# Where the next head's projections stand in an attention loop: six pieces, one to a step, and two places for the keys

**Profile.** How to read it: one execution, slowest core, us unless ns; L and a number is a source line. 1 busy time by engine, 2 the same in 40 slices (tenths; PEclk the granted TensorE clock), 3 DMA queues, 4 the chain that set the end, 5 groups by cost and what they waited for, 6 DMA issues and landing times. The chain is left out here.

```text
span 2514.4 us, 38699 instructions
## 1 busy us (share of the span) xinstructions
PE 2124.7 (85%) x14446; PEld 1614.4 (64%) x14446; DVE 1605.2 (64%) x3166; ACT 1024.2 (41%) x1498; POOL 654.6 (26%) x475
## 2 busy tenths in 40 slices
PE   6889978998898998898898799889794996888784
PEld 5885547887776887777787677777583553333331
DVE  8996264677564767664777564677553324799964
ACT  1113125566344656343666343566430022144442
POOL 0000034100554100554100544200430000277763
PEclk9999989999999999899999999899997997898987
DMA  1101322777322767420787511677714300000001
GB/s 58 41 33 44 100 80 43 129 139 139 81 68 45 138 128 141 100 64 25 136 137 138 120 51 38 116 132 126 156 67 151 75 10 20 1 1 0 1 1 41
DMA packets 488150, 195.74 MB, mean 78 GB/s; under 512 B 441077, under 2 KB 457461, under 8 KB 487969
## 3 DMA queue, kind: packets, MB, share of 16 engines
q1 hardware_dynamic: 487969, 193.31, 36.0%
HBM read 62.94 MB, written 25.45 MB: 35 GB/s over the span
## 5 line engine op out<-in xcount | busy, mean ns | idle before, releaser
L667 PE MATMUL psum<-turned_probability_parts,values_high 125*128 125x125 bf16 x1600 | 296.5, 228 | 109.6 <-issue 52.7
L829 DVE CUSTOM_DVE_ANT_0 probabilities<-psum,counts 125x1250 f32<-125x1250 f32 x160 | 233.6, 1460 | 169.8 <-PE psum L669 169.0
L669 PE MATMUL psum<-turned_probability_parts,values_low 125*128 125x125 bf16 x1600 | 296.9, 228 | 0.0
L668 PE MATMUL psum<-turned_probability_parts,values_high 125*128 125x125 bf16 x1600 | 296.7, 228 | 0.0
L1348 ACT ACTIVATE probabilities<-probabilities,row_peaks 125x1250 f32<-125x1250 f32 x160 | 214.6, 1341 | 190.8 <-DVE row_peaks L833 189.3
L1513 DVE SCALAR_TENSOR_TENSOR probability_parts<-probabilities,row_masses,probability_parts 125x1250 bf16<-125x1250 f32 x160 | 243.8, 1524 | 18.1 <-ACT probability_parts L1358 16.4
L667 PEld LDWEIGHTS psum<-turned_probability_parts,values_high 125*128 125x128 bf16 x1600 | 164.2, 103 | 126.5 <-issue 119.9
L1875 POOL TENSOR_TENSOR logs_and_shifts<-logs_by_source,target_shifts_spread 125x1250 f32<-125x1250 f32 x80 | 207.9, 2615 | 126.5 <-ACT target_shifts_spread L2008 67.6
L1358 ACT ACTIVATE probability_parts<-probabilities,row_masses 125x1250 bf16<-125x1250 f32 x160 | 214.2, 1339 | 63.8 <-DVE row_masses L841 51.9
L2114 PE MATMUL psum<-probabilities_turned,values_and_ones 125*65 125x512 f32 (+1 forms) x480 | 200.1, 564 | 21.7 <-ACT probabilities_turned L2025 11.4
L667 PE MATMUL psum<-keys_high,queries_high 128*125 128x512 f32 (+1 forms) x480 | 186.4, 388 | 24.9 <-DVE row_peaks L829 19.8
(11 more groups left out here) (276 smaller groups left out, 4987.7 us busy)
## 6 DMA issues: line engine op xcount, KB each, us to landing
weight_stage<-in_L_gnn_m_w SPq DMA_DIRECT2D x32, 256.0 KB, 2.6
block_inputs_kept<-nodes SPq DMA_DIRECT2D x8, 896.0 KB
counts_kept<-counts_by_target_rows SPq DMA_DIRECT2D x10, 625.0 KB, 3.5
counts_by_target<-counts_kept SPq DMA_DIRECT2D x1, 6103.5 KB
logs_kept<-counts SPq DMA_DIRECT2D x1, 5468.8 KB
nodes<-block_inputs_kept SPq DMA_DIRECT2D x12, 448.0 KB
turned_probability_parts<-probability_parts SPq DMA_TRANSPOSE x320, 3.6
logs_by_source<-logs_kept SPq DMA_DIRECT2D x1, 4375.0 KB
```

The costliest lines, as they stand in the source:

```text
L667: pe.matmul(out, lh, rh, start=first, stop=False, skip_group_check=True)
L668: pe.matmul(out, lh, rl, start=False, stop=False, skip_group_check=True)
L669: return pe.matmul(out, ll, rh, start=False, stop=last, skip_group_check=True)
L829: dve.tensor_tensor_reduce(prob[0:TILE, T % 2, :], scores, fx.count_src[0:TILE, i, 0:NODES], scale, MASKED, ALU.add, ALU.max, p[:, 0:1]).t ...
```

**Old kernel.**

| what | value |
|---|---|
| median of 3 runs | 2524.13 us (2521.79 to 2526.44) |
| profiled execution, its own time | 2516.15 us |
| its span, first to last instruction | 2514.4 us |
| TensorE matmul busy | 2124.7 us, 85% |
| VectorE busy | 1605.2 us, 64% |
| ScalarE busy | 1024.2 us, 41% |
| GpSimd busy | 654.6 us, 26% |
| mean granted TensorE clock | 0.939 of full speed |

**Computes.**

```python
for i in range(NUM_BLOCKS):                       # 4
    y = cond_layer_norm(x, cond, s1_w[i], ...)
    q = (y @ wq[i] + bq[i]).reshape(N, H, Dh) * Dh ** -0.5      # H = 4 heads, Dh = 128
    k = (y @ wk[i] + bk[i]).reshape(N, H, Dh)
    v = (y @ wv[i] + bv[i]).reshape(N, H, Dh)
    scores = einsum('ehd,ehd->eh', q[src], k[dst])
    attn = segment_softmax(scores, src)
    x = x + segment_sum(attn[:, :, None] * v[dst], src).reshape(N, D) @ wo[i] + bo[i]
    y = cond_layer_norm(x, cond, s2_w[i], ...)
    x = x + relu(y @ m_w1[i] + m_b1[i]) @ m_w2[i] + m_b2[i]
```

**Modification.** The six pieces are cut as the scores are (512, 512 and 226 columns) and take their turn at steps 3, 5, 6, 8 and 9 of the running head and step 0 of the next, each after that step's scores and before the weighted values of three steps earlier. The order is keys 0, queries 0, keys 2, queries 1, keys 1, queries 2. The first and the last piece of the keys have a second place, used by odd heads. The weighted values of the last three steps of a head move into the next head's steps 0 to 2. ScalarE and VectorE follow the new order, weights come keys first, and GpSimd's clearing of the last partitions of the probability parts is done in the first block only. (`projection_of`, `keys_of` and `projected` pick a piece's kind, cut and place.)

```diff
-        PROJECTIONS = ((0, 0), (0, 1), (1, 0), (1, 1), (1, 2), (0, 2))
-        PROJ_CUTS = ((0, 500), (500, 1000), (1000, NODES))
-        CUT_TILES = (4, 8, TILES)
+        FIRST_PROJECTIONS = ((0, 0), (1, 0), (0, 1), (1, 1), (1, 2), (0, 2))
+        PROJECTIONS = ((1, 0), (0, 0), (1, 2), (0, 1), (1, 1), (0, 2))
+        NEXT_AT = {3: 0, 5: 1, 6: 2, 8: 3, 9: 4}
+        CUT_TILES = (5, 9, TILES)
...
-            return 7 if c in (0, 1, 5) else score_bank(h, 1) + c - 2
+            return score_bank(h, 1) if c == 4 else 7
...
+        def keys_of(h, cut):
+            if h % 2 == 1 and cut != 1:
+                return other_first if cut == 0 else other_last
+            return keys[cut]
...
+        def projection_at(h, i):
+            if i == 0 and h > 0:
+                return h, 5
+            return (h + 1, NEXT_AT[i]) if h < HEADS1 - 1 and i in NEXT_AT else None
...
 # GpSimd
-                pool.memset(parts[96:128], 0.0).then_inc(parts_clear, 1)
-                pool.wait_ge(parts_clear, 2 * b + 1)
+                if b == 0:
+                    pool.memset(parts[96:128], 0.0).then_inc(parts_clear, 1)
+                    pool.wait_ge(parts_clear, 1)
                 pool.memset(parts[:, :, :, TILE:128], 0.0).then_inc(parts_clear, 1)
...
-                        pool.wait_ge(proj_prod, 24 * b + 6 * h + 6)
+                        pool.wait_ge(proj_prod, 24 * b + 6 * h + (5 + k if h > 0 else 6))
...
 # TensorE, project(b, h, c)
+                else:
+                    if c < 2:
+                        pe.wait_ge(w_ready, 24 * b + 6 + 2 * h + 1 + c)
+                    if c == 4:
                         pe.wait_ge(scored, 40 * b + 10 * h - 1)
+                    else:
+                        pe.wait_ge(proj_low, 24 * b + 6 * h + min(c, 4))
...
 # TensorE
                     for i in range(TILES):
                         scores(h, i)
+                        if projection_at(h, i):
+                            project(b, *projection_at(h, i))
                         if i >= LAG:
                             weighted(h, i - LAG)
-                        if h < HEADS1 - 1 and i in (5, 8):
-                            project(b, h + 1, (int(i == 8),))
-                        if i == 0 and h > 0:
-                            weighted(h - 1, TILES - 2)
-                            project(b, h, (5,))
-                            weighted(h - 1, TILES - 1)
-                    if h < HEADS1 - 1:
-                        project(b, h + 1, (2, 3, 4))
-                        weighted(h, TILES - 3)
-                    else:
-                        for i in range(TILES - LAG, TILES):
-                            weighted(h, i)
+                        elif h > 0:
+                            weighted(h - 1, i - LAG + TILES)
+                for i in range(TILES - LAG, TILES):
+                    weighted(HEADS1 - 1, i)
...
 # ScalarE
                         if i >= 1:
                             high_part(h, i - 1)
+                        elif h > 0:
+                            high_part(h - 1, TILES - 1)
                         exponentials(h, i)
+                        if projection_at(h, i):
+                            projected_high(b, *projection_at(h, i))
                         if i >= LAG:
                             attend(h, i - LAG)
-                        if more and i in (6, 9):
-                            projected_high(b, h + 1, (int(i == 9),))
...
-                    high_part(h, TILES - 1)
-                    if more:
-                        projected_high(b, h + 1, (2, 3, 4))
-                        attend(h, TILES - 3)
...
 # VectorE
                         if i >= 1:
                             row_mass(dve, i - 1, T - 1)
+                            if projection_at(h, i - 1):
+                                projected_low(b, *projection_at(h, i - 1))
+                        elif h > 0:
+                            row_mass(dve, TILES - 1, T - 1)
+                            projected_low(b, *projection_at(h - 1, TILES - 1))
                         wait_apart(dve, fx, qk_done, T + 1)
...
                         row_scores(dve, psum[0:TILE, at:at + NODES], i, T, HDIM1 ** -0.5)
-                        if i == 0 and h > 0:
-                            projected_low(b, h, (5,))
                         if i >= 1:
                             low_part(h, i - 1)
-                        if more and i == 7:
-                            projected_low(b, h + 1, (0,))
+                        elif h > 0:
+                            low_part(h - 1, TILES - 1)
```

More of the change, by code:

```diff
@@ L689, in second_layer @@
         row_a = place("slot_a_bias_row", [128, DIM], F32)
-        attended = packer(nc, SLOT_A_AT)("attended_turned", [128, HEADS1 - 1, NODES], F32)
+        place = packer(nc, SLOT_A_AT)
+        attended = place("attended_turned", [128, HEADS1 - 1, NODES], F32)
+        other_first = [place(f"other_first_keys_{p}", [128, CUTS[0][1]], F32R) for p in ("high", "low")]
         place = packer(nc, SLOT_B_AT)
@@ L694, in second_layer @@
         place = packer(nc, SLOT_B_AT)
-        qk = [[place(f"{w}_{p}", [128, NODES], F32R) for p in ("high", "low")] for w in ("queries", "keys")]
+        queries = [place(f"queries_{p}", [128, NODES], F32R) for p in ("high", "low")]
+        keys = [[place(f"keys_{k}_{p}", [128, z - a], F32R) for p in ("high", "low")] for k, (a, z) in enumerate(CUTS)]
         place = packer(nc, VALUES_AT)
@@ L706, in second_layer @@
         pt = place("turned_probability_parts", [128, 2, 2 * TILES, 128], BF16)
-        parts = packer(nc, WORK_AT + TILES * DIM * 4)("probability_parts", [128, 2, 2 * TILES, 128], BF16)
+        place = packer(nc, WORK_AT + TILES * DIM * 4)
+        parts = place("probability_parts", [128, 2, 2 * TILES, 128], BF16)
+        other_last = [place(f"other_last_keys_{p}", [128, NODES - CUTS[2][0]], F32R) for p in ("high", "low")]
         early = packer(nc, HEADW_AT)("early_rows", [128, EARLY, DIM], F32)
@@ L815, in projection_bank, with projection_of, projected @@
                 return (3, 7)[c % 2]
-            return 7 if c in (0, 1, 5) else score_bank(h, 1) + c - 2
+            return score_bank(h, 1) if c == 4 else 7
+        def projection_of(h, c):
+            return (FIRST_PROJECTIONS if h == 0 else PROJECTIONS)[c]
+        def keys_of(h, cut):
+            if h % 2 == 1 and cut != 1:
+                return other_first if cut == 0 else other_last
+            return keys[cut]
+        def projected(h, c, part):
+            w, cut = projection_of(h, c)
+            return queries[part][:, CUTS[cut][0]:CUTS[cut][1]] if w == 0 else keys_of(h, cut)[part][:, :]
+        def projection_at(h, i):
+            if i == 0 and h > 0:
+                return h, 5
+            return (h + 1, NEXT_AT[i]) if h < HEADS1 - 1 and i in NEXT_AT else None
         def weighted_bank(h, i):
@@ L883, in block_inputs @@
                 for i in range(4):
-                    weight(b, 4 + i, head_of((wq, wk)[i % 2], b, i // 2))
+                    weight(b, 4 + i, head_of((wk, wq)[i % 2], b, i // 2))
                 for t0, t1_ in SPILLS:
@@ L906, in _ @@
                             k = 8 + 2 * h + (i == 8)
-                            weight(b, k, head_of((wq, wk)[k % 2], b, h + 2))
+                            weight(b, k, head_of((wk, wq)[k % 2], b, h + 2))
                         if h == HEADS1 - 2 and i in (5, 8):
@@ L1036, in between @@
                     for i in (0, 1):
-                        split(b, 4 + i, hw[:, 0, i], hw[:, 1, i])
+                        split(b, 4 + i, hw[:, 0, 1 - i], hw[:, 1, 1 - i])
                     pool.wait_ge(bias_loaded, 48 * b + 16)
@@ L1053, in _ @@
                 pool.wait_ge(v_low, 10 * b + 10)
-                pool.memset(parts[96:128], 0.0).then_inc(parts_clear, 1)
-                pool.wait_ge(parts_clear, 2 * b + 1)
+                if b == 0:
+                    pool.memset(parts[96:128], 0.0).then_inc(parts_clear, 1)
+                    pool.wait_ge(parts_clear, 1)
                 pool.memset(parts[:, :, :, TILE:128], 0.0).then_inc(parts_clear, 1)
+                pool.wait_ge(parts_clear, b + 2)
                 for h in range(HEADS1 - 1):
-                    if h == 0:
-                        pool.wait_ge(parts_clear, 2 * b + 2)
                     if h == 1:
@@ L1065, in _ @@
                         i = 6 + 2 * h + k
-                        pool.wait_ge(proj_prod, 24 * b + 6 * h + 6)
-                        split(b, i, hw[:, 0, i % 2], hw[:, 1, i % 2])
+                        pool.wait_ge(proj_prod, 24 * b + 6 * h + (5 + k if h > 0 else 6))
+                        split(b, i, hw[:, 0, 1 - k], hw[:, 1, 1 - k])
             between(LAYERS1 - 1)
@@ L1145, in value_rows, with project @@
                 rows_product(t, 4 + t % 2, wa, 24 * b + 2 if t == 0 else None).then_inc(v_prod, 1)
[L1147 to L1151, removed]
+            def project(b, h, c):
```

(68 more changed lines are left out.)

**Forecast.** TensorE was taken to set the pace of the first three heads. 44 us at 12 head boundaries plus 9 us from the clearing made 53 us; less 3 us for VectorE's waits, this gave 2474 us, range 2452 to 2499.

**Outcome.** New time over old: 0.9663, so faster.

The kernel after the change takes 2440.5 us (median, 2438.18 to 2442.59), the one before 2525.28 us beside it: a ratio of 0.9663, 95% interval 0.9643 to 0.9683, or 84.8 us less.

The account below looks back on a forecast made before the run.

Parts of the forecast that it names:

- What bounds it: In the second layer's attention TensorE sets the pace of the first three heads, busy 50.57 of 55.03 us in one.
- The cause of the wait at the next head's step 3: Three projections in a row at a head's end, 8.6 us without scores, starve the softmax; TensorE then waits 3.26 us.
- The net gain at a boundary, 3.7 us: At each of 12 head boundaries, idle time and slow matmuls saved less waits that stay: about 3.7 us, together 44 us.
- slow matmuls: Matmuls behind the long wait, at clock 0.97: about 1.5 us of a 55 us head, expected to go.
- a boundary wait: At the next head's first scores, TensorE still waits for the low part of the middle keys, 0.5 to 1 us.
- small waits: Waits elsewhere than at the next head's first scores, which may add 1 us.
- The clearing: GpSimd's 4.36 us clearing of the parts' last partitions goes in three of four blocks: about 3 us each, 9 us.
- The 3 us taken off for VectorE: VectorE needs 36 to 38 us a head and must keep close to TensorE; 3 us off for its own waits.
- The way to a slower time: Projection copies ahead of attended copies delay TensorE 1 us at each of 60 pieces: near 2531 us; slower has chance 0.05.

**Why the time fell further than predicted.**

The kernel took 2440.5 us instead of the 2474 predicted, below the range of 2452 to 2499: 84.8 us less than before, where 50 were forecast (53 less 3 taken off). The direction was right. The cause given for the wait was mostly not the one at work: the main cause of the gain is that the weighted values of a head's last two steps are carried over into the next head's steps 1 and 2, which alone makes the kernel before 40.8 us faster. And the sum was too small in two terms. Within attention the gain is 80.3 us: 54.0 in the twelve heads that follow another head, where 44 were forecast; 26.3 in the four heads that begin a block, where 9 were forecast; and the 3 us taken off.

- **What bounds it: right.** TensorE sets the pace of the first three heads of a block. After the change it idles 0.5 to 1.6 us in each of the eight second and third heads, which take 49.4 us on average, at full clock.
- **The cause of the wait at the next head's step 3: wrong.** The prediction said that three projections in a row, 8.6 us without scores, let VectorE and ScalarE run dry, and that spreading them removes the wait. With the three put back in a row in the kernel after, the time rose by only 12.5 us (5.4 us within attention) and the clock of the second and third heads stayed at full speed. With only the weighted values of a head's last two steps moved from the next head's step 0 to its steps 1 and 2, and all else as before, the time fell by 40.8 us by the medians (35 by the ratio, with an interval of 26 to 43). With the weighted values early again in the kernel after (and the first piece one step later), it took 2536.1 us, though the pieces stayed spread; with the first piece later alone it took 2460.2. Run in step 0, they hold up step 1's scores; VectorE makes step 0's low part only behind step 1's mask, and that part's transposing DMA has to land before the new head's first weighted values. From step 1's first scores to there it took 8.9 us, in which TensorE had 5.7 us of scores and nothing else to run, so it stood 3.3 us. Carrying them over is the largest single cause on either side: 40.8 us put in alone, 75.8 us taken out again (which adds two new waits in step 0), where taking out any other part costs 47.4 us or less. The diff showed this move, and the prediction didn't price it.
- **The net gain at a boundary, 3.7 us: too small.** 4.5 to 5.0 us of idle time and about 1.5 us of slow matmuls were read rightly, and 0.5 to 1 us of a boundary wait and 1 us of small waits were taken off. These terms leave 4.0 to 5.0 us, not 3.7. Measured over the eight second and third heads the gain is 5.6 us each: 3.8 us of idle time (4.6 before, 0.8 after) and 1.8 us of matmul time, since the mean clock is 1.00 in all eight instead of 0.97 in seven of them. The boundary wait is 0.36 us, and small waits of 0.3 to 1.2 us show in four heads only. The projection ahead of the weighted values is what hides the boundary wait: with it behind them the wait is 1.74 us. The last head of each block gained 2.3 us.
- **Missing from the sum: the first head of each block.** A block begins with no weighted values to run, and TensorE waits for the first probabilities. The first keys' piece at step 3, possible because those keys have a second place, fills that wait. One step later the kernel takes 19.7 us more (16.9 us within attention), the wait before the first weighted values is 1.8 to 2.7 us in the four blocks instead of 0 to 0.5, and the heads' mean clock 0.90 to 0.93 instead of 0.93 to 1.00. The prediction counted 12 boundaries and, of these four beginnings, the clearing alone.
- **The clearing: right.** Forecast 9 us; with it put back in three blocks the kernel takes 7.9 us more, for the reason given: VectorE's first peaks now end ScalarE's wait.
- **The 3 us taken off for VectorE:** hardly anything of the kind shows; a head in the middle of a block ends 5.6 us sooner with VectorE as busy as before (37.8 and 38.2 us against 37.6), and TensorE's one regular wait for it is the 0.36 us.
- **The way to a slower time,** 1 us lost at each of 60 pieces: didn't happen. A second or third head, with its six pieces, idles 0.8 us in all on average.

Four parts measured singly (two weighted values carried over, the first piece at step 3, pieces not in a row, the clearing) add up to 40.8 + 19.7 + 12.5 + 7.9 = 80.9 of 84.8 us by the medians, but to 38.4 + 16.9 + 5.4 + 3.2 = 63.9 of 80.3 us within attention. One is measured from the kernel before and three from the kernel after, so they needn't add. The four leave out the place of the pieces within a step: with all six behind the weighted values, as five of them stood before the change, attention takes 35.9 us more, 19.7 of it in the first heads and 17.6 in the second and third. That includes the first piece's cover of the first wait; put in for its 16.9, the sum is 82.9 of 80.3 us. So the place of the pieces is a likely source of what is missing. That no other part works with it wasn't tried, and the place wasn't changed in the kernel before alone.

**What to carry to other kernels.**

In a loop where one engine runs a stage some steps behind another, look at the seam between two rounds of it: work of the old round that is finished "at once" leaves the engine with nothing to do while the new round fills, and holds up the new round's first work. Here carrying it over at one unit a step took 40.8 us off. Work that depends on nothing in the loop (here the next head's projections) is best placed just ahead of a known wait, be it the fill at the beginning or the dependence of the next step on that work. And when a trace shows a long gap-free stretch and a wait some steps later, count what the engine ran in between and follow back what ended the wait, before blaming the stretch.

**What the runs showed of the hardware.**

A wait of 3.3 us can cost more than itself: behind the 3.26 us wait before the change the granted clock averaged 0.60 over 4.2 us, with matmuls starting every 0.105 instead of 0.055 us. Not every such wait does so. The eight second and third heads of the kernel before each have one of 3.3 to 3.6 us, and seven of them a mean clock of 0.97; the eight with the weighted values early again have one of 3.2 to 3.6 us, and six of them 0.94 to 0.97. In the kernel after, and with only the two weighted values carried over, the longest waits in these heads are 0.4 to 2.0 us, and all sixteen have 1.00.

The last 490 us or so of the program (from 245 us behind the end of attention, untouched code) took 486 us at a mean clock of 0.87 in the kernels before and after, 497 us at 0.85 with piece 0 at step 4 and with the pieces behind the weighted values, and 489 to 491 us in the other four. I had not expected untouched code to move by 11 us; what sets its clock was not tried.
